# Row maxima moved into the transposed q by two transfers of two rows each, with a longer time counted for it in the list scheduler

## The diff under test

The four transfers of one row each, from 8 partitions of `mT`, become two transfers of two rows each, from 16 partitions. For that GpSimd writes the parts in the order (parity, part, column) where it was (part, parity, column). The semaphore is counted accordingly, and the scheduler's constant `ROWS` goes from 2.1 to 3.6.

```diff
-    LAT, DRAIN, ROWS = 0.06, 0.17, 2.1
+    LAT, DRAIN, ROWS = 0.06, 0.17, 3.6
...
-                    for part in range(2):
-                        for parity in range(2):
-                            row = ROWT * parity + SROWS + part
-                            sp.dma_start(qT[row:row + 1, half, bass.ds(2 * g, 2), :],
-                                         mT[half][16 * part + 8 * parity:16 * part + 8 * parity + 8, :]).then_inc(max_rows[half], 16)
+                    for parity in range(2):
+                        row = ROWT * parity + SROWS
+                        sp.dma_start(qT[row:row + 2, half, bass.ds(2 * g, 2), :],
+                                     mT[half][16 * parity:16 * parity + 16, :]).then_inc(max_rows[half], 16)
...
-                        pe.wait_ge(max_rows[0], 64 * (gg + 1))
+                        pe.wait_ge(max_rows[0], 32 * (gg + 1))
...
-                        pe.wait_ge(max_rows[1], 64 * (gg + 1))
+                        pe.wait_ge(max_rows[1], 32 * (gg + 1))
...
-                    pool.tensor_copy(mb[half][:, 0:16], nm[:])
+                    parts = mb[half][:].rearrange("p (r k c) -> p r k c", r=2, k=2)
+                    both = nm[:].rearrange("p (r c) -> p r c", r=2)
+                    pool.tensor_copy(parts[:, :, 0, :], both)
                     pool.drain()
-                    pool.tensor_tensor(mb[half][:, 16:32], nm[:], mb[half][:, 0:16], ALU.subtract).then_inc(max_ready, 1)
+                    pool.tensor_tensor(parts[:, :, 1, :], both, parts[:, :, 0, :], ALU.subtract).then_inc(max_ready, 1)
```

## The program it belongs to

```python
q = _apply_rope((x @ Wq).reshape(B, S, 32, 16).transpose(0, 2, 1, 3), cos, sin)
k = _apply_rope(...)                     # 8 heads, each repeated 4 times
scores = jnp.einsum('bhqd,bhkd->bhqk', q, k) / jnp.sqrt(16)
scores = jnp.where(causal, scores, neg)
probs = jax.nn.softmax(scores, axis=-1)
out = jnp.einsum('bhqk,bhkd->bhqd', probs, v)
```

## The kernel as it stood

| | before |
|---|---|
| time, median of 3 runs | 2251.81 us (2249.94 to 2259.16) |
| profiled execution's own time | 2245.53 us |
| its span | 2243.5 us |
| TensorE matmuls busy | 1946.5 us (87%) |
| VectorE busy | 1314.2 us (59%) |
| ScalarE busy | 1088.0 us (48%) |
| GpSimd busy | 699.3 us (31%) |
| mean granted TensorE clock | 0.923 |

### Profiler output for the unedited kernel

How to read it: one execution, slowest core, us unless ns; L and a number is a source line. 1 busy time by engine, 2 the same in 40 slices (tenths; PEclk the granted TensorE clock), 3 DMA queues, 4 the chain that set the end, 5 groups by cost and what they waited for, 6 DMA issues and landing times.

```text
span 2243.5 us, 42090 instructions
## 1 busy us (share of the span) xinstructions
PE 1946.5 (87%) x12963; PEld 994.5 (44%) x12963; DVE 1314.2 (59%) x2863; ACT 1088.0 (48%) x1664; POOL 699.3 (31%) x985
## 2 busy tenths in 40 slices
PE   5999988989999889899998897989988979999930
PEld 3534435544334355453343554534435545555520
DVE  4679835645788456467884564678845612222238
ACT  2557762435567624355776233557762412222236
POOL 2212213532122235321222354212213633222345
PEclk9889989998899899987998999889999989999975
DMA  2122232320000022100000121000001349999978
GB/s 76 66 96 96 96 114 101 143 75 1 11 12 12 30 72 93 48 5 11 12 12 30 46 68 46 6 11 12 12 20 61 145 158 361 363 362 363 361 234 308
DMA packets 101223, 232.87 MB, mean 104 GB/s; under 512 B 23655, under 2 KB 23655, under 8 KB 92816
## 3 DMA queue, kind: packets, MB, share of 16 engines
q1 hardware_dynamic: 74160, 191.07, 22.9%
q0 software_dynamic: 24576, 35.07, 6.5%
q10 hardware_dynamic: 2272, 4.06, 0.5%
HBM read 141.59 MB, written 126.48 MB: 119 GB/s over the span
## 4 chain that ended last, share of the span: by engine, by line
PE 57%; issue 11%; DVE 11%; DMA 9%; POOL 4%; ACT 3%; DVEq 2%; POOLq 1%; SPq 1%; ACTq 0%
PE ps L770 10%; DVE rmax L1245 8%; PE ps L709 8%; DMA ew_sb<-w_ew_dram 6%; PE ps L664 6%; PE ps L909 5%; PE ps L856 4%; PE ps L790 4%; PE ps L882 3%; PE ps L665 3%; PE ps L895 2%; PE ps L684 2%; POOL dispatch_scratch L1565 2%; PE ps L716 2%; PE ps L942 1%
## 5 line engine op out<-in xcount | busy, mean ns | idle before, releaser
L1245 DVE TENSOR_REDUCE rmax<-ps 128x1 f32<-128x512 f32 (+3 forms) x1280 | 732.1, 630 | 190.1 <-PE ps L719 115.3
L1054 ACT ACTIVATE pr<-ps 128x1024 f32<-128x1024 f32 (+3 forms) x768 | 585.7, 812 | 243.6 <-PE ps L790 237.6
L709 PE MATMUL ps<-kT,qT 48*128 48x512 f16 (+3 forms) x1536 | 397.0, 349 | 34.2 <-DVE rmax L1245 23.8
L770 PE MATMUL ps<-pr,v_ones 128*32 128x512 f32 (+3 forms) x3072 | 349.8, 530 | 7.8 <-POOL pr L1519 4.4
L1519 POOL TENSOR_SCALAR_AFFINE_SELECT pr<-pr 128x512 f32<-128x512 f32 x256 | 162.1, 638 | 506.8 <-ACT pr L1054 505.3
L790 PE MATMUL ps<-qT,kT 50*128 50x512 f16 (+3 forms) x1536 | 304.1, 346 | 16.3 <-ACT pr L1054 7.5
L709 PEld LDWEIGHTS ps<-kT,qT 48*128 48x128 f16 x1536 | 123.0, 94 | 345.2 <-DVE rmax L1245 281.1
L1565 POOL DMA_INDIRECT dispatch_scratch<-x,slot_i x192 | 190.4, 991 | 69.5 <-issue 69.5
L909 PE MATMUL ps<-ew_sb,gxT 128*128 128x384 f32 x512 | 190.8, 496 | 9.2 <-DMA ew_sb<-w_ew_dram 9.1
L716 PE MATMUL ps<-above,sel 64*128 64x128 bf16 x1024 | 189.9, 226 | 0.0
L1584 POOL DMA_INDIRECT acc_scratch<-eo,etok x64 | 98.6, 1541 | 246.6 <-DVE eo L1386 218.5
(11 more groups left out here) (156 smaller groups left out, 2667.0 us busy)
## 6 DMA issues: line engine op xcount, KB each, us to landing
ew_sb<-w_ew_dram SPq DMA_DIRECT2D x64, 1152.0 KB, 10.3
dispatch_scratch<-blank SPq DMA_DIRECT2D x8, 2308.0 KB, 8.1
gx<-dispatch_scratch SPq DMA_DIRECT2D x64, 288.5 KB, 10.2
xin<-x_dram SPq DMA_DIRECT2D x32, 256.0 KB, 2.7
acc_scratch<-blank SPq DMA_DIRECT2D x32, 256.0 KB, 2.1
xres<-x_dram SPq DMA_DIRECT2D x32, 256.0 KB, 3.0
x_scratch<-x SPq DMA_DIRECT2D x32, 256.0 KB, 2.0
acc_scratch<-ysh SPq DMA_DIRECT2D x32, 256.0 KB, 2.2
```

Source lines behind the costliest of these rows:

```text
L709: last = pe.matmul(o, qT[r:r + SROWS, half, 2 * g + h // 2, q % QPH * P:(q % QPH + 1) * P], kT[r:r + SROWS, g, kh * HALF:kh * HALF + w], s ...
L770: last = pe.matmul(ps[32 * h:32 * h + 32, 6, c0:HALF], v_ones[g % 2][:, kt, :], pr[i % SLOTS][:, h, 0:HALF - c0], start=kt == 0, stop=kt = ...
L1054: act.activation(pr[i % SLOTS][:, 2 * pair:2 * pair + 2, 0:HALF - c0], ps[:, 2 + 2 * pair:4 + 2 * pair, 0:HALF - c0], ACT.Exp, scale=facto ...
L1245: dve.tensor_reduce(dst[:, heads[0] % 2, heads[0] // 2:heads[0] // 2 + n, q % QPH], ps[:, BANK_OF[item], 0:n * w].rearrange("p (h k) -> p ...
```

## Timing with the edit

The edit hardly moved the run time (-0.42%).

| | before | after |
|---|---|---|
| time, median of 17 runs each | 2259.16 us (2249.25 to 2270.06) | 2249.31 us (2243.12 to 2256.06) |
| ratio, with 95% interval | | 0.9958 (0.9943 to 0.9974) |
| profiled execution's own time | 2245.53 us | 2256.06 us |
| its span | 2243.5 us | 2253.9 us |

The changed kernel is faster by 0.42%, about 9.5 us. So the spans of the two traces must not be compared as they stand; the stage that was changed can be.

What follows compares the result with a forecast made beforehand. The prediction took the latency of handing over the rows of maxima in attention as the bound; 2251.81 us less 6 for the transfers and 3 for the order gave about 2243 us, between 2225 and 2256.

Steps and rivals of the forecast that it cites:

- The waits of TensorE for the rows, 7.3 us in 8 places, go away: Attention stage: TensorE no longer blocks at the first transposed scores of second halves; its waits were 7.3 us in all.
- With two transfers the rows are there 2.7 us after the copy: Handover of maxima, first second half of batch 0: last issue 1.59 us earlier, rows landing after 2.7 us, not 4.3.
- About 6 us for the transfers and 3 us for the order, added to 9 us: Attention stages: 6 us from the shorter handover plus 3 us from score units listed earlier, taken off 2251.81 us.
- Removing the waits is worth at most 7.3 us: Whole run: TensorE's waits for these transfers cap that gain at about 7.3 us, less where VectorE is behind.
- The longer count starves ScalarE (the way to the slower side): Most of 32 second halves: transposed scores 0.9 us late, 14 us lost less 6, about 2260 us; slower by over 0.5%: 0.12.
- GpSimd's strided writes cost nothing: GpSimd's writes of the maxima in the changed order: counted as nothing in the forecast.

## Review

### Why the prediction was right in its sum and wrong in how it put it together

The main cause: in the first key heads of each batch, TensorE, which takes its list in order, stood at the first transposed scores of a second half until the rows of maxima had landed, and VectorE, behind it, ran out of score units. The change ends it in two ways, by a longer time counted for the rows in the list scheduler (3.6 us for 2.1), which lists score units ahead of those scores, and by two transfers in place of four. It cut VectorE's idle time in front of score units from 184.9 and 180.3 us (two profiles of before) to 170.8 and 174.1 us (two of after), 10.2 us on average, and the attention stages by 9.6 us on average (932.6 to 923.0 us), while the median of 17 runs fell by 9.9 us. A kernel with a still longer handover shows the same link: eight transfers in place of four brought VectorE's idle time to 276.5 us and the median up by 102 us, though a lower granted clock (0.894 to 0.899 over the run, before 0.921 to 0.929) has a share in that.

Most of the gain is the order. In the profiles TensorE's granted clock fell once more to 1.2 GHz in the first key heads of three of the eight batches of before and of none of the eight of the change, so the size is better read at a like clock. In batches in which the granted clock ran alike, the end of the sixth key head came 2.6 to 2.8 us earlier with the whole change, 2.5 to 2.7 us earlier with the longer count and the four transfers of before, and 1.3 to 1.5 us earlier with the two transfers and the count of before. Four times that, an estimate for the launch, is some 11, 10 and 6 us.

- **The time.** Forecast 2243 us, measured 2249.31 us, and 0.42% less than before where 0.39% less was forecast. The forecast started from 2251.81 us, the median of three runs; that of 17 is 2259.16 us, and these 7.4 us are more than the 6.3 us between forecast and measurement.
- **The waits of TensorE for the rows, 7.3 us in 8 places, go away.** They did; no such wait is left.
- **With two transfers the rows are there 2.7 us after the copy.** With the transfers alone changed, the transposed scores started 2.9 us after the copy without a wait, so the rows were there by then. In the changed kernel it earned nothing there: the scores started 4.1 us after the copy, since the list has three more score units ahead of them.
- **About 6 us for the transfers and 3 us for the order, added to 9 us.** This step failed. At a like clock the transfers alone are worth some 6 us a launch, as forecast, but the order alone some 10 us and not 3, and both together some 11 us and not the sum. The order ends the waits for the rows by itself, so the shorter handover then finds little left. In whole runs the count alone gave 0.9960 (0.9940 to 0.9979), the transfers alone 0.9940 (0.9918 to 0.9962), both 0.9958 and 0.9948. That the order's term was too small and the adding made up for it is luck.
- **Removing the waits is worth at most 7.3 us.** This is neither refuted nor shown. The two transfers alone remove all of the waits; at a like clock they gain some 6 us, within the bound. Their median fell by 12.2 us (2257.20 to 2245.01), but at a higher granted clock (median 0.9295 for 0.925). What the bound leaves out is that VectorE can be short for longer than TensorE stands: at the first second half of batch 0 TensorE stood 1.06 us and VectorE 1.52 us.
- **The longer count starves ScalarE (the way to the slower side).** Part of it is real: at the first second half of batch 0 ScalarE waited 5.38 us with the change and 3.89 us with the transfers alone. It did not reach the end: after the third key head, every version but the one with eight transfers needs about 26 us a head, and the attention stages with and without the longer count took 921.3 to 924.6 and 924.1 us.
- **GpSimd's strided writes cost nothing.** The two instructions took 0.20 and 0.22 us before and after.

The two profiles first at hand point the other way. The profiled execution of the changed kernel took 10.5 us longer than that of before, because the stages outside attention took 25.8 us more in it. That is of the executions: a second profile of the kernel before took 13.8 us more there than the first.

What stays open: why the kernel with the two transfers alone, which gains less at a like clock, was no slower in whole runs. Its granted clock was higher (0.926 to 0.931, with the whole change 0.922 to 0.928); whether the shorter handover brings that about was not tried.

### What to carry to other kernels

Two repairs of the same stall do not add up: a shorter transfer and other work listed ahead of its consumer are alternatives, so price the stall once and try each alone. In a list that an engine executes in order, a time counted too short (2.1 us for a handover of 4.3) blocks everything listed behind it; the price is read from the waits of the engine that is starved behind (here 1.52 us at one place), and not only from the wait of the one that stands (1.06 us). Before a difference of half a per cent is explained from two traces, look at a second trace of the same kernel, and compare stretches in which the clock ran alike.

### What the hardware showed that was not expected

**Packets.** The transfer of two rows did not only save issues; by the packet counts it is also built otherwise. From 118.5 to 127 us the DMA view counts packets under 512 bytes; the three lines are of before, of the transfers alone, and of eight transfers.

```profile
DMA packets 691, 1.40 MB, mean 165 GB/s; under 512 B 80, under 2 KB 80, under 8 KB 690
```

```profile
DMA packets 794, 1.70 MB, mean 200 GB/s; under 512 B 52, under 2 KB 52, under 8 KB 793
```

```profile
DMA packets 91, 0.08 MB, mean 9 GB/s; under 512 B 64, under 2 KB 64, under 8 KB 90
```

80 is 4 x (8 + 8) + 16, 52 is 2 x (16 + 2) + 16, and 64 is 8 x (4 + 4), if a transfer consists of its pieces of 256 bytes and one closing packet for each DMA engine that it uses, with 8, 2 and 4 engines, and if the 16 in the first two windows are those of a clearing transfer that lands there. The page's totals fit as well: 101223 packets before and 99431 after, 1792 fewer, are 256 x 16 less 128 x 18. This is an inference from counts that fit, not a reading of engines. The Trainium skill, page "DMA: Bandwidth & Descriptors", section "Why a DMA increments its semaphore by 16 and not by 1", says that a transfer is spread over the largest number of engines up to 16 that divides the slowest dimension of both of its access patterns, and that each engine used closes with one count on the semaphore. By that, two rows at the destination allow only two engines, and the counts agree. For the few KB of a transfer it cost nothing that shows: the rows had landed within 2.9 us of the copy.

**TensorE's clock.** The two profiles of before differ by 8.3 us in attention. In the second batch, 43 to 110 us after the first copy of the maxima, the granted clock was 0.92 in the first profile (part of the time at 1.2 GHz) and 1.00 in the second, 2.4 GHz throughout. The windows view (start and end, us; busy us of PE, PEld, DVE, ACT, POOL with counts; granted clock; DMA share; GB/s) of the first:

```profile
541.00:584.00 43.00, 37.33 (x254) 15.30 (x252) 29.19 (x53) 22.17 (x29) 6.52 (x15) 0.64 0.02 7
584.00:651.00 67.00, 63.98 (x632) 25.91 (x631) 56.74 (x104) 42.82 (x64) 15.94 (x37) 0.92 0.03 10
```

and of the second:

```profile
543.90:586.90 43.00, 35.79 (x255) 14.49 (x253) 29.63 (x54) 22.75 (x30) 6.77 (x15) 0.72 0.02 7
586.90:653.90 67.00, 63.66 (x674) 26.86 (x674) 59.66 (x109) 45.37 (x68) 17.28 (x39) 1.00 0.03 11
```

VectorE got 56.74 us of work done in the first and 59.66 us in the second. In both batches the clock had been low before, 0.64 and 0.72 in the first 43 us, of which TensorE was busy for 37.33 and 35.79 us.

Such a fall came in three of the eight batches in the two profiles of before (granted clock 0.92, 0.92 and 0.95 over the 67 us; in the other five 1.00) and in none of the eight in the two profiles of the change, nor in the four with the two transfers alone. In those three the clock fell to 1.2 GHz 59 us after the first copy of the maxima, within 0.3 us of the end of TensorE's second wait for the rows; in the other five the same wait was followed by no such fall. They reached the end of the sixth key head after 188.8 to 189.7 us, the other five after 185.8 to 186.4 us. A wait for the rows is not needed for such a fall: with the count of 3.6 alone and with the count of 2.8, where no such wait is left, one batch in four had 0.97. What decides which of the two happens was not tried.

**ScalarE's late activation.** Once a batch, after its last table load for the gate, ScalarE stood some 8 to 9 us in seven of the eight profiles, with a releaser that the trace does not know. Its cause is open.
